# A Mamba layer and a deformable convolution on eight cores: corner weights in PSUM, four corners summed on TensorE, offsets as nine long matmuls

### What does this kernel compute?

```python
x = x + mamba(gn(x))                       # layer 0: a selective scan over the 16384 pixels
# layer 1, a modulated deformable 3 x 3 convolution
g = gn(x)
offset = conv3x3(g, offset_w)              # 18 channels: y and x of nine taps
mask = sigmoid(conv3x3(g, mask_w))         # 9 channels
# for each tap and pixel: the position, its four neighbours, bilinear weights
val = w00 * at(y0, x0) + w01 * at(y0, x1) + w10 * at(y1, x0) + w11 * at(y1, x1)   # 0 outside
col = val * mask                           # 128 channels x 9 taps
x = x + einsum('op,bphw->bohw', weight, col)
```

### Which lines change?

The corner weights move from SBUF to a PSUM bank. DVE's pair sums are dropped: PE turns and adds all four corners in PSUM, eight instructions for each of four rows instead of four. Offsets and masks are made channels first, with the 27 columns of `w_off` as the stationary operand and 512 pixels moving (nine matmuls a tile); ACT copies the 27 rows out and takes the sigmoid of nine of them, and PE turns the rows back to pixels first. The convolution of a tap runs two taps behind, with three buffers on either side of ACT's copy. A gather buffer comes free when PE has turned it. The first three slabs are loaded during GN2; the rows outside the image are zero in DRAM, set in the first normalization, and get an affine of zero. The core of the diff:

```diff
+            sp.wait_ge(zeros_ready, 1)
+            sp.dma_start(slabs[0, :, 0:W], zeros[:, :]).then_inc(K["edges_cleared"], 16)
+            sp.dma_start(slabs[NU - 1, :, W + T:], zeros[:, :]).then_inc(K["edges_cleared"], 16)
...
-            sp.dma_start(K["w_off"][:, :, :], A["w_off"]).then_inc(layer1_loaded, 16)
+            with nc.allow_non_contiguous_dma(reason="columns in another order, once"):
+                sp.dma_start(K["w_off"][:, :, 0:KK], A["w_off"][:, :, 2 * KK:NO]).then_inc(layer1_loaded, 16)
+                sp.dma_start(K["w_off"][:, :, KK:NO], A["w_off"][:, :, 0:2 * KK]).then_inc(layer1_loaded, 16)
...
-            sp.wait_ge(cols_ready, 1)
-            sp.dma_start(slabs[0, :, 0:W], mean_cols[:, :]).then_inc(edges_stored, 16)
-            sp.dma_start(slabs[NU - 1, :, W + T:], mean_cols[:, :]).then_inc(edges_stored, 16)
+
+        @block.gpsimd
+        def _(pool):
+            pool.wait_ge(K["edges_cleared"], 32)
+            for v in range(3):
+                load_slab(pool, K, D, slabs, v)
...
-    RG, RS = 8, 4
-    RV, RT, RX = 2, 2, SLAB_SLOTS
+    RG = 8
+    RV, RT, RX = 3, 3, SLAB_SLOTS
+    LAG = 2
+    OFFSETS_AT = {2: (0,), 3: (1,), 4: (2,), 5: (3,), 6: (4, 5), 7: (6,), 8: (7, 8)}
...
-        wts = n.sb("wts", [P, 2, KK, ROWS, 4])
         G = n.sb("gathered", [P, RG, ROWS, 4 * C])
-        S = n.sb("pair_sums", [P, RS, ROWS, 2 * C])
         vt = n.sb("sampled", [P, RT, T])
-        oc = n.ps("offsets", [P, 2, T])
+        off_psum = n.ps("offset_rows_psum", [NO, T])
+        oc = n.ps("offsets", [P, T])
+        wts_bank = n.ps("wts", [P, T])
         vp = n.ps("sampled_psum", [P, RV, T])
         acc = n.ps("conv_out", [P, 2, T])
-        mask_turn = n.ps("mask_turn", [KK, T])
-        tap_psum = n.ps("mask_out_psum", [KK, T])
+        turned_off = oc[:, 0:ROWS * NO].rearrange("p (r o) -> p r o", o=NO)
+        mask = turned_off[:, :, 0:KK]
+        wts = wts_bank[:, 0:2 * KK * ROWS * 4].rearrange("p (s k r q) -> p s k r q", s=2, k=KK, r=ROWS)
+        tap_psum = vp[0:KK, RV - 1, 0:C]
...
-                    wait(pool, added, tap + 1 - RG)
+                    wait(pool, turned, tap + 1 - RG)
...
-            def masks(v):
+                last = nc.scalar.activation(gs[:, v % 2, :, 1:W + 1], xs[:, v % RX, :].rearrange("p (y x) -> p y x", x=W),
+                                            ACT.Identity, bias=K["affine2"][:, 1:2], scale=K["affine2"][:, 0:1])
+                last.then_inc(normal, 1)
+                outer = {0: (0, 0), NV - 1: (ROWS + 1, 1)}
+                if v in outer:
+                    y, side = outer[v]
+                    act.wait_ge(normal, v + 1)
+                    act.wait_ge(edge_affine, 1)
+                    last = nc.scalar.activation(gs[:, v % 2, y, 1:W + 1], xs[:, v % RX, y * W:(y + 1) * W], ACT.Identity,
+                                                bias=edge_ab[:, side, 1:2], scale=edge_ab[:, side, 0:1])
+                    last.then_inc(edged, 1)
+
+            def copy_offsets(v):
+
                 act.wait_ge(off_out, v + 1)
-                wait(act, pos_ready, v)
-                wait(act, mask_turned, v)
-                nc.scalar.activation(mask[:, :, :], oc[:, v % 2, 0:ROWS * NO].rearrange("p (r o) -> p r o", o=NO)[:, :, 2 * KK:NO],
-                                     ACT.Sigmoid).then_inc(mask_ready, 1)
-
-            def copy_masks(v):
-                act.wait_ge(mask_turned, v + 1)
-                wait(act, conved, KK * (v - 1))
-                nc.scalar.activation(mask_rows[:, v % 2, :], mask_turn[:, :], ACT.Copy).then_inc(mask_rows_ready, 1)
+                wait(act, conved, KK * (v - 2) + 1)
+                wait(act, off_turned, v - 1)
+                nc.scalar.activation(off_rows[:, v % 2, :], off_psum[:, :], ACT.Copy).then_inc(off_copied, 1)
+                act.wait_ge(off_copied, v + 1)
+                nc.scalar.activation(off_rows[0:KK, v % 2, :], off_psum[0:KK, :], ACT.Sigmoid).then_inc(rows_ready, 1)
...
-            def offsets(v, part):
-                if part == 0:
-                    pe.wait_ge(g_ready, v + 1)
-                    wait(pe, pos_ready, v - 1)
-                for i in range(OFF * part, min(OFF * (part + 1), ROWS * KK)):
-                    r, k = divmod(i, KK)
-                    last = pe.matmul(oc[:, v % 2, r * NO:(r + 1) * NO], gs[:, v % 2, r + k // 3, k % 3:k % 3 + W],
-                                     K["w_off"][:, k, :], start=k == 0, stop=k == KK - 1)
-                if part == PARTS - 1:
+            def offsets(v, k):
+
+                if k == 0:
+                    pe.wait_ge(normal, v + 1)
+                    if v in (0, NV - 1):
+                        pe.wait_ge(edged, 1 + (v > 0))
+                    wait(pe, rows_ready, v)
+                last = pe.matmul(off_psum[:, :], K["w_off"][:, k, :], gs[:, v % 2, k // 3:k // 3 + ROWS, k % 3:k % 3 + W],
+                                 start=k == 0, stop=k == KK - 1)
+                if k == KK - 1:
                     last.then_inc(off_out, 1)
 
-            def turn_masks(v):
-                pe.wait_ge(mask_ready, v + 1)
-                wait(pe, mask_rows_ready, v)
+            def turn_offsets(v):
+
+                pe.wait_ge(rows_ready, v + 1)
+                wait(pe, pos_ready, v)
                 for r in range(ROWS):
-                    last = pe.transpose(mask_turn[:, r * W:(r + 1) * W], mask[:, r, :], K["ident"][:, :])
-                last.then_inc(mask_turned, 1)
+                    last = pe.transpose(turned_off[:, r, :], off_rows[:, v % 2, r * W:(r + 1) * W], K["ident"][0:NO, 0:NO])
+                last.then_inc(off_turned, 1)
 
             def turn(v, k):
 
                 tap = v * KK + k
-                pe.wait_ge(added, tap + 1)
+                pe.wait_ge(weighted, tap + 1)
                 wait(pe, copied, tap + 1 - RV)
                 for r in range(ROWS):
-                    for q in range(2):
-                        last = pe.matmul(vp[:, tap % RV, r * W:(r + 1) * W], S[:, tap % RS, r, q * C:(q + 1) * C],
-                                         K["ident"][:, :], start=q == 0, stop=q == 1)
+                    for q in range(4):
+                        last = pe.matmul(vp[:, tap % RV, r * W:(r + 1) * W], G[:, tap % RG, r, q * C:(q + 1) * C],
+                                         K["ident"][:, :], start=q == 0, stop=q == 3)
                 last.then_inc(turned, 1)
 
-            def shift(v):
-
-                wait(pe, finished, v - 1)
-                pe.wait_ge(mask_rows_ready, v + 1)
-                pe.matmul(acc[:, v % 2, :], D["mask_out"][:, :], mask_rows[:, v % 2, :], start=True, stop=False)
-
-            def conv(v, k):
-                tap = v * KK + k
+            def conv(tap):
+
+                v, k = divmod(tap, KK)
+                if k == 0:
+                    wait(pe, finished, v - 1)
+                    pe.wait_ge(rows_ready, v + 1)
+                    pe.matmul(acc[:, v % 2, :], D["mask_out"][:, :], off_rows[0:KK, v % 2, :], start=True, stop=False)
                 pe.wait_ge(copied, tap + 1)
                 pe.matmul(acc[:, v % 2, :], D["w_tap"][:, k, :], vt[:, tap % RT, :],
                           start=False, stop=k == KK - 1).then_inc(conved, 1)
...
             pe.wait_ge(taps_ready, 2)
             for v in range(NV):
-                shift(v)
                 for k in range(KK):
+                    tap = v * KK + k
                     turn(v, k)
-                    if k > 0:
-                        conv(v, k - 1)
+                    if tap >= LAG:
+                        conv(tap - LAG)
                     if v + 1 < NV and k == 1:
-                        turn_masks(v + 1)
+                        turn_offsets(v + 1)
                     if v + 2 < NV:
-                        offsets(v + 2, k)
-                conv(v, KK - 1)
+                        for j in OFFSETS_AT.get(k, ()):
+                            offsets(v + 2, j)
+            for tap in range(NV * KK - LAG, NV * KK):
+                conv(tap)
...
-                dve.wait_ge(mask_ready, v + 1)
-                raw = oc[:, v % 2, 0:ROWS * NO].rearrange("p (r o) -> p r o", o=NO)[:, :, 0:2 * KK]
-                link(dve.tensor_tensor(pos[:, :, :], raw, K["base"][:, :, :], ALU.add))
+                dve.wait_ge(off_turned, v + 1)
+                link(dve.tensor_tensor(pos[:, :, :], turned_off[:, :, KK:NO], K["base"][:, :, :], ALU.add))
...
-            def pair(v, k):
-                tap = v * KK + k
-                dve.wait_ge(weighted, tap + 1)
-                wait(dve, turned, tap + 1 - RS)
-                g = G[:, tap % RG, :, :]
-                dve.tensor_tensor(S[:, tap % RS, :, :], g[:, :, 0:2 * C], g[:, :, 2 * C:4 * C], ALU.add)\
-                    .then_inc(added, 1)
...
+            link(dve.tensor_scalar(edge_in[:, 0:1], K["base"][:, 0, 0:1], 0.0, None, ALU.is_ge))
```

(98 more changed lines are left out.)

### What does the profiler show before the change?

One profiled execution on the slowest core, in us unless ns is written; L12 is line 12 of the kernel. 1 busy time (PEld: TensorE's weight loads), 2 busy tenths in 40 slices (PEclk: granted clock), 3 DMA queues, 4 the chain that ended last, 5 costly groups with the idle time before them and its releaser, 6 DMA issues. The chain is left out here.

```text
span 3991.4 us, 27874 instructions; the slowest of 8 cores (3930.1 to 3991.4 us)
## 1 busy us (share of the span) xinstructions
PE 2535.3 (64%) x9701; PEld 1667.1 (42%) x9701; DVE 3412.6 (85%) x1837; ACT 1245.1 (31%) x2252; POOL 2511.9 (63%) x1140
## 2 busy tenths in 40 slices
PE   3566666666666656666666666666456758577776
PEld 1333333333433333334333333333345646456564
DVE  3999999999999999999999999999944537545555
ACT  2343344333433433334334333343310101011110
POOL 0666666656666566566566565656637868868886
PEclk8666666666666666666666666666557869678877
DMA  5333334434333344333334443333334555545554
GB/s 158 121 102 102 102 115 136 130 110 123 102 102 102 118 134 130 113 118 102 102 102 124 134 127 112 116 102 100 100 108 143 165 153 157 172 129 169 173 167 142
DMA packets 230674, 500.43 MB, mean 125 GB/s; under 512 B 21099, under 2 KB 98054, under 8 KB 213126
## 3 DMA queue, kind: packets, MB, share of 16 engines
q1 hardware_dynamic: 180372, 340.07, 28.3%
q0 software_dynamic: 47360, 157.32, 13.7%
q10 hardware_dynamic: 2802, 1.25, 0.1%
HBM read 444.55 MB, written 54.02 MB: 125 GB/s over the span
## 5 line engine op out<-in xcount | busy, mean ns | idle before, releaser
L561 POOL TENSOR_TENSOR dBu<-delta_u,B_rows 128x1026 f32<-128x1026 f32 x512 | 1641.6, 3211 | 963.8 <-DVE states L719 819.8
L719 DVE TENSOR_TENSOR_SCAN states<-dA,B_rows,dBu 128x1025 f32<-128x1025 f32 x512 | 1994.9, 3901 | 0.0
L638 PE MATMUL y_turned<-ident,states_C 128*128 128x128 f32 x4096 | 849.7, 378 | 1058.2 <-DVE states_C L728 894.7
L638 PEld LDWEIGHTS y_turned<-ident,states_C 128*128 128x128 f32 x4096 | 685.6, 195 | 1363.9 <-DVE states_C L728 1170.5
L912 POOL DMA_INDIRECT gathered<-table,index x576 | 772.4, 1341 | 232.9 <-issue 154.0
L728 DVE TENSOR_TENSOR states_C<-states,C_rows 128x1024 f32<-128x1024 f32 x512 | 795.4, 1558 | 0.0
L503 ACT ACTIVATE dA<-delta,a_neg 128x512 f32<-128x512 f32 x1024 | 675.6, 707 | 0.1
L495 ACT ACTIVATE B_rows<-states 128x2 f32<-128x2 f32 x510 | 104.5, 205 | 1706.0 <-DVE states L719 1705.6
L1071 DVE TENSOR_TENSOR gathered<-gathered,wts 128x2048 f32<-128x2048 f32 x144 | 330.0, 2294 | 315.8 <-DMA gathered<-table,index 309.1
L987 PE MATMUL sampled_psum<-ident,pair_sums 128*128 128x128 f32 x2304 | 403.8, 339 | 225.2 <-DVE pair_sums L1078 122.5
L987 PEld LDWEIGHTS sampled_psum<-ident,pair_sums 128*128 128x128 f32 x2304 | 364.1, 244 | 271.0 <-DVE pair_sums L1078 146.0
(11 more groups left out here) (121 smaller groups left out, 1420.9 us busy)
## 6 DMA issues: line engine op xcount, KB each, us to landing
B_rows<-bc_dram SPq DMA_DIRECT2D x128, 1024.0 KB, 12.6
C_rows<-bc_dram SPq DMA_DIRECT2D x128, 1024.0 KB, 10.6
table<-x_pixels SPq DMA_DIRECT2D x128, 256.0 KB, 6.7
gathered<-table,index POOLq DMA_INDIRECT x576
gn_x<-in_x SPq DMA_DIRECT2D x8, 1024.0 KB, 11.7
x_tile<-in_x SPq DMA_DIRECT2D x32, 256.0 KB, 6.6
x_slabs<-x_tile SPq DMA_DIRECT2D x32, 256.0 KB, 2.0
out<-x_slab SPq DMA_DIRECT2D x16, 256.0 KB
```

The costliest lines, as they stand in the source:

```text
L561: nc.gpsimd.tensor_tensor(dbu[:, i % RD, :, :], du[:, U % 2, :, :], Bb[:, m:m + 1, NH - 1:].to_broadcast([P, NH, 1 + T]), ALU.mult).then_i ...
L638: last = pe.matmul(y_turn[:, blk, h * P:(h + 1) * P], pr[:, i % RP, h, blk * P:(blk + 1) * P], K["ident"][:, :], start=m == 0 and blk % 2 ...
L719: dve.tensor_tensor_scan(both(hs, i % RH), both(dA, i % RA), both(dbu, i % RD), kept[:, m, 0:1], ALU.mult, ALU.add).then_inc(scanned, 1)
```

### How fast was the old version?

| | before |
|---|---|
| median of three executions, us | 3999.56 (3987.3 to 4020.72) |
| the profiled execution's span, us | 3991.4 |
| deformable stage in it, from POOL's first gather to the end, us | 2968.3 to 3991.4 |
| PE, DVE, POOL busy over the whole span, us | 2535.3, 3412.6, 2511.9 |
| mean granted TensorE clock, slowest core | 0.671 |

### Did it help?

The kernel now needs 1.4% less time.

| | before | after |
|---|---|---|
| median of 20 executions, us | 4017.94 (3978.59 to 4167.03) | 3962.04 (3916.15 to 4072.71) |
| ratio to before, 95% interval | | 0.9859 (0.9823 to 0.9895) |
| profiled execution's span, us | 3991.4 | 3921.8 |
| mean of one gather's issue on POOL, ns | 1341 | 946 |

The change makes the kernel 1.4% faster, about half of what was forecast. The ratio leaves out executions in which one die was disturbed.

The account below looks back on a forecast made before the run. POOL's gather issue bounds the kernel before, PE after. Saving 85 us over 144 taps (956 to 871 us) and 25 us at the start gives 3999.6 - 110 = 3890 us, range 3805 to 4000 us.

Parts of the forecast that it names:

- POOL's issue of gathers set the pace before: Steady stretch before the change: POOL's four gather issues take 6.5 us of a 6.64 us tap, and PE waits on them.
- DVE's operations with both operands in SBUF held it up: A gather's issue takes 2.82 us beside such a multiply, 0.95 us alone; freed, four issues take 4.9 us a tap.
- the sum: Steady stretch before the change: 956 us for 144 taps, 6.64 us each, the base for the forecast saving of 85 us.
- PE becomes the limit at 5.65 us a tap at full clock: PE per tap after the change: turning 3.7 us, convolution 0.86, offsets 0.86, bias and turning back 0.2.
- 6.05 us a tap as an allowance for a clock that is not full: Steady stretch after the change: 5.65 us raised to 6.05 us a tap, 871 us for 144 taps, 85 us less.
- The forecast of 25 us for the start: Start: earlier slabs and 18 instead of 72 offset instructions for the first two tiles save an estimated 25 us.
- The rival it named: PE's ten extra instructions a tap starved or slow: clock 0.78, 7.2 us a tap, near 4060 us; slower by over 1%: 0.15.

### Why was the prediction right about the limits and wrong about the size?

**The prediction said that POOL's issue of gathers set the pace before, and that DVE's operations with both operands in SBUF held it up.** Right on undisturbed cores, those without pauses or a lower clock. A gather's issue took 1341 ns on average before and takes 946 ns after, with the longest down from about 3.07 us to 1.3 us. With the weights alone put back into SBUF a mean issue took 1346 ns on core 0, undisturbed cores ended at 3906 to 3952 us instead of 3787 us, and the kernel took 4027.89 us beside 4005.18 us of the kernel before. With the weights in PSUM as the only change undisturbed cores ended at 3755 to 3789 us, so this part alone is enough for all of their gain. One reading was loose: the sum divided 956 us by 144 taps, while POOL issued the gathers of 134.5 taps (538) in them. That core took 7.1 us a tap; an undisturbed one took 6.59 us ((3913.3 - 2964.8) / 144), close to the 6.5 us of four issues. The slower core was the one with pauses, and the sum did not ask why.

**It said that PE becomes the limit at 5.65 us a tap at full clock.** Right for the cores that nothing disturbs: 5.60 us from turn to turn in dense work, PE busy 200.00 of 200 us, 5.64 us a tap over the stage ((3787.6 - 2975.6) / 144), and nearly every such core ends at 3783 to 3791 us, where the kernel before took about 3930 to 3980 us. When PE turned only two of the four corners, such cores ended at 3694 to 3715 us.

**It then took 6.05 us a tap as an allowance for a clock that is not full, and this step failed.** That term was mis-sized, and for the wrong reason: nothing in the sum stood for time in which PE stops without a wait. With the changed kernel run again, the core that ended last had a granted clock of 0.99 over 600 us of the stage, and still needed (3933 - 2974) / 144 = 6.7 us a tap. The main cause of the small gain is that TensorE on the four cores of one die pauses between matmuls of one and the same tap: in that run core 5 did 3374 matmuls in a 600 us stretch in which core 0 did 3832, and 507 against 800 at the start, and ended 147 us later. The kernel's time is that of its slowest core, so of some 150 to 185 us that undisturbed cores gained, the kernel kept about 57 (4017.94 x 0.0141). That 3962 us still lies between the 3805 and 4000 us of the forecast is owed to the width of that range.

**What the pauses hang on is the number of gathers, not their bytes and not PE's load.** With rows of half the size, at 92 GB/s instead of 173, the late core stayed at 3935 us. With half as many gathers it ended at 3793 us and the ratio to before was 0.9534; that halved the indirect DMAs, their descriptors and POOL's work together, and which of them counts is open. With half of PE's turning taken away the pauses stayed (86 and 163 us before the turning instructions of two late cores).

**The change did not make the pauses; it took away what hid them.** In the kernel before, the slowest profiled core had 153 us of them and ended about 60 us after undisturbed cores. Another had 58 us and ended no later than an undisturbed one (3935 against 3936 us), as its PE waited 134 us for DVE where the undisturbed one waited 266 us. After the change PE waits for DVE about 5 us, and 93 us of recorded pauses go with an end 147 us later. Slack does not always hide them: with PE turning only two corners, 112 us of pauses still cost 168 us. With the weights in PSUM as the only change, undisturbed cores ended at 3755 to 3789 us and the late die at 3907 to 3986 us, and the kernel took 4012.82 us beside 4005.18 us. Whether a faster issue of gathers also makes the pauses longer is open. In that run the late die had 182 to 292 us of them, more than the 153 us of before; but with the weights alone back in SBUF one core still had 139 us of them at a mean issue of 1211 ns, against 93 us at 946 ns with the whole change.

**In the profiled execution the clock did cost as well.** Cores 4 and 5 were never idle there and had a granted clock of 0.81, between its two levels of 1.2 and 2.4 GHz; a tap took 6.71 us instead of 5.60 us, and they ended at 3920 and 3922 us, 10 and 12 us behind the latest core with pauses. In 15 of the 20 executions all of cores 4 to 7 ended at 3783 to 3796 us, and in 12 of the 20 the core that ended last had a mean clock of 0.75 to 0.77 over its span, that of most undisturbed cores. So the clock is the second cause; that these cores paused is inferred, as only the profiled executions have a trace. The Trainium skill (TensorE: Matmul & The Clock Gate, section "Seeing it yourself") states that a peak-current limiter takes a whole die to 13/16 of the clock once three of its cores run dense matmuls. By that rule the trace agrees in the level, 0.81, and not in the extent: cores 6 and 7 of the same die kept 1.00 through the same stretch, and with the changed kernel run again all four cores of the other die were busy 600 of 600 us at 1.00.

**The forecast of 25 us for the start** was too much for an undisturbed core: its first tap was turned at 2981.8 us before and at 2975.6 us after (core 7). On core 3 of the kernel before it was 3011.3 us, and the forecast took that core for all of them: PE already paused there, from about 2979 us on, between the short matmuls of the offsets.

**The rival it named**, PE's extra instructions starved or slow, was near in kind and wrong in its price and cause: it priced a clock of 0.78 at 4060 us, where the late core had 0.99, and tied the loss to the number of PE's instructions, which half as many gathers left as it was while the late core came in at 3793 us.

Open: why mostly one die pauses, which was not the same one in all runs; and what is late. The pauses look like instructions that arrive late, but no run shows it. The Trainium skill (Runtime: NRT & Kernel Launch, section "Instruction fetch mechanics") states that an engine's sequencer fetches its instructions in blocks of 16 KiB through a DMA queue of its own; by that rule the profile agrees in the size, since the larger instruction queue moved 0.44 MB in 27 packets on the late core in 600 us. Whether those fetches stand behind the gathers was not tried.

### What carries over to other kernels?

Give DVE's large two-operand work one operand in PSUM when POOL issues DMAs beside it: here this alone was the difference between issues of 0.95 us and of up to 3 us. Look at all cores before sizing a gain: the slowest one sets the time, and an average over its busy and idle time hides whether it is slow by its clock, by waiting, or by pauses inside a run of matmuls. When a change takes the slack out of an engine, look in the trace for gaps that this slack has hidden: the kernel before had up to 153 us of them. Count the number of gathers as a cost for the other engines; whether fewer and larger ones that fetch the same data would do better was not tried.

### What did the runs show of the hardware that was not expected?

- Pauses of TensorE inside 32 matmuls without a wait (mostly 0.4 to 3 us each, the longest 3.4 us on core 5), on one die in the profiled executions, all but gone (4.6 us) when POOL issues 220 gathers in 600 us instead of 380, unchanged when the bytes are halved.
- A granted clock of 0.81 that holds while TensorE is never idle, on two cores of a die while the two others keep 1.00.
- DVE's multiply of 2048 float32 values a partition takes 2278 ns with a broadcast operand in PSUM and 2293 ns with it in SBUF.
